# Sorting all tokens into one region per expert: 85 expert tiles become 71, and the tiles wait for every scatter

## Chip, cores and metric

One core of one Trainium2 chip. The metric is the device time of one execution in microseconds; all tensors are float32. The whole program is one launch.

## What is computed

A transformer layer on x of shape (16, 256, 128), 4096 tokens of width 128:

- x + attention(layernorm(x)): 16 heads of width 8, rotary positions, softmax over 256 keys in each of 16 batches, output projection with bias.
- x + ffn(layernorm(x)): a shared expert and 8 routed experts, hidden width 256, all of the form (silu(t W1) * (t W3)) W2.

The routing is what this change touches:

```
gates = sigmoid(xf @ Wg)
vals, idx = top_k(gates, 2)
vals = vals / vals.sum(-1)
w = zeros((T, 8)).at[arange(T)[:, None], idx].add(vals)
shared = silu(xf @ Ws1) * (xf @ Ws3) @ Ws2
h = silu(einsum('td,edf->tef', xf, We1)) * einsum('td,edf->tef', xf, We3)
routed = einsum('tef,efd,te->td', h, We2, w)
out = (shared + routed) / 3
```

So each token goes to 2 of 8 experts: 8192 rows of expert work, 64 full tiles of 128 rows and what padding adds.

## The kernel before

**Attention.** A software pipeline over 16 batches, iterations i = -2 to 17. Iteration i makes Q, K and V of batch i + 2 (front), the row maxima of batch i + 1 (`unit` on TensorE, L1075, reduced on VectorE by `reduce`, L795), the scores, exponentials and values of batch i, the output and residual of batch i - 1, and second norm and gate logits of batch i - 2. TensorE's order is written out by hand: unit(u) needs the reduce of unit u - 2, since two PSUM banks alternate. VectorE, ScalarE (one `exp_head` for each head, L513) and GpSimd have lists of their own that follow it. GpSimd does the square roots of the norms (`root`, L353 to L361), the sum of the rotated halves, the low parts and the padded keys (L417, L420); from iteration 14 on there is no front work.

**Routing.** Batches are in three groups, `GB = (6, 6, 4)`. For a group VectorE picks the two best experts (`route_top`), normalises their gates (`route_weights`), TensorE counts with two small matmuls (`count_routes`), VectorE makes prefix sums (`route_counts`), the first tile of each expert (`route_starts`), the slot of each row (`route_slots`) and the expert of each tile (`route_owners`). Each operation waits for the one before by a semaphore (`step`). Group 0 is routed in iteration 14 (`ROUTE_AT`), group 1 in 15 and 16, group 2 in the shared stage and among the tiles. A group has 2 * tiles + 7 slots, since each expert's last tile of the group may be partly filled: 31 + 31 + 23 = 85 tiles.

**Scatter.** GpSimd sends each normed row twice, to its two slots in DRAM: 64 indirect DMAs (L373) of 128 rows, 512 bytes a row. 8 of group 0 stand in iteration 15, 4 in iteration 16, the rest behind the last root. The regions are zeroed before (ZERO_AT, L297), since padded rows are computed too.

**Shared chunks and tiles.** After the attention TensorE does `SH1 = 3` of the 8 chunks of 512 tokens of the shared expert (`shared_up` L1295 and L1297, `shared_down` L1309; VectorE multiplies in `shared`, L946, and adds in `residual`, L955). Then come the tiles: SyncE loads three tiles at a time from DRAM (L316) into two buffers, when the scatters of their group have landed; TensorE transposes a tile (`tokens_T`, L1322), ScalarE copies it, VectorE copies the expert's up weights (`weights`, L988), TensorE does `tile_up` (L1337) and `tile_down` (L1349), ScalarE applies silu (L625) and copies the result (L633), SyncE saves three tiles at a time (L322). The two are ordered by hand: in each turn of TensorE's loop the transpose of tile i + 2, the up of tile i, the down of tile i - 2. The other five shared chunks follow.

**Gather and combine.** GpSimd fetches each token's two result rows (64 indirect DMAs, L389), a group when all its tiles are saved. VectorE adds them, weighted, to X (`combine`, L966, four operations for each of 16 halves of a chunk), ten halves among the tiles (`COMBINE_AT`), the rest with the last chunks. SyncE stores each chunk (L340).

## Time and profile before

| | before |
|---|---|
| median of 3 runs | 518.07 us (517.69 to 519.23) |
| the profiled execution: its time, its span | 517.29 us, 515.5 us |
| TensorE matmul busy | 476.6 us (92%) |
| VectorE busy | 374.8 us (73%) |
| ScalarE busy | 300.4 us (58%) |
| GpSimd busy | 346.2 us (67%) |
| mean granted TensorE clock | 0.96 of full |

The span is from the first to the last instruction; the execution's own time is 1.8 us more. Times in the rows are us from the start of the span. A row of the order of time gives start, duration, engine, line, operation, what it writes and reads, a count when like ones are merged, and in brackets how long the engine was idle ahead of it and what ended that. "issue" stands where nothing in the profile ended it. PE is TensorE, DVE VectorE, ACT ScalarE, POOL GpSimd, SP SyncE.

### The profile page before, as it was taken

What the parts mean: (1) busy time and instruction counts of PE and PEld (TensorE: products, weight loads), DVE (VectorE), ACT (ScalarE), POOL (GpSimd) and SP (SyncE); (2) the same over time, 40 slices, a digit from 0 to 9 for tenths busy, and PEclk for the clock granted to TensorE, in tenths of its full rate; (3) what the DMA queues carried; (4) which work ended last, traced back from release to release, by engine and by line L of the source; (5) the groups of instructions that cost most, each with busy time, mean ns of one, the idle gap of its engine ahead of it and who ended that gap; (6) DMA issues with size and microseconds to landing.
All of it is one profiled execution on the core that took longest, in us unless ns stands there. A gap on an engine that the chain in (4) does not pass through costs nothing. (4 is left out here: it accounts for less than half of the span.)

```text
span 515.5 us, 11910 instructions
## 1 busy us (share of the span) xinstructions
PE 476.6 (92%) x3711; PEld 376.1 (73%) x3711; DVE 374.8 (73%) x919; ACT 300.4 (58%) x738; POOL 346.2 (67%) x567
## 2 busy tenths in 40 slices
PE   4589999999999999999999699598999999999994
PEld 3346777777777777777777466357999999999663
DVE  5388688888888788887888888246766568767446
ACT  2115668767776886787687468333555555555310
POOL 4695887688678767777885406777777277067771
PEclk9659999999999999999999899789999999999998
DMA  5442154323223322634232001113444455344532
GB/s 156 100 105 53 41 173 139 91 64 96 58 70 75 94 60 59 208 95 125 65 71 52 18 2 40 40 53 97 132 143 134 123 139 141 91 133 124 153 94 76
DMA packets 55917, 48.73 MB, mean 95 GB/s; under 512 B 7345, under 2 KB 50481, under 8 KB 55857
## 3 DMA queue, kind: packets, MB, share of 16 engines
q1 hardware_dynamic: 51760, 39.58, 28.4%
q0 software_dynamic: 4096, 8.40, 5.6%
q8 instruction: 32, 0.52, 0.5%
q14 instruction: 29, 0.23, 0.1%
HBM read 16.36 MB, written 17.43 MB: 66 GB/s over the span
## 5 line engine op out<-in xcount | busy, mean ns | idle before, releaser
L795 DVE TENSOR_REDUCE MX<-ps 128x2 f32<-128x512 f32 x256 | 169.4, 686 | 48.1 <-PE ps L1075 45.8
L513 ACT ACTIVATE PR<-ps 128x512 f32<-128x512 f32 x256 | 147.6, 601 | 65.1 <-PE ps L1093 63.5
L1075 PE MATMUL ps<-KZ,QK 96*128 96x512 f32 x256 | 119.3, 472 | 12.5 <-DVE MX L795 7.9
L1093 PE MATMUL ps<-QK,KZ 128*128 128x256 f32 x512 | 114.2, 307 | 0.5 <-ACT PR L513 0.4
L1093 PEld LDWEIGHTS ps<-QK,KZ 128*128 128x128 f32 x512 | 91.1, 191 | 29.9 <-issue 18.1
L389 POOL DMA_INDIRECT PR<-ys,SLOT x64 | 63.3, 990 | 42.8 <-DMA ys<-late 23.3
L1337 PE MATMUL ps<-tok,VX 128*128 128x128 f32 x680 | 90.0, 275 | 2.1 <-DVE VX L988 2.0
L420 POOL TENSOR_SCALAR KZ<-QK,cst 128x256 fp32r<-128x256 f32 x192 | 89.4, 488 | 0.0
L1337 PEld LDWEIGHTS ps<-tok,VX 128*128 128x128 f32 x680 | 82.6, 192 | 2.8 <-DVE VX L988 2.8
L373 POOL DMA_INDIRECT xs<-XN,SLOT x64 | 63.1, 986 | 19.5 <-issue 19.5
L1044 PE MATMUL ps<-PR,VX 128*32 128x256 f32 x1024 | 74.2, 385 | 1.3 <-ACT PR L513 0.9
L1075 PEld LDWEIGHTS ps<-KZ,QK 96*128 96x128 f32 x256 | 50.6, 199 | 29.9 <-issue 12.4
L417 POOL TENSOR_TENSOR KZ<-QK,cst 128x256 fp32r<-128x256 f32 x64 | 39.7, 620 | 33.7 <-DMA QK<-HL 33.7
L625 ACT ACTIVATE VX<-ps 128x256 f32<-128x256 f32 x85 | 32.7, 385 | 50.6 <-PE ps L1337 46.0
L988 DVE COPY VX<-up_raw 128x512 f32 x85 | 39.0, 459 | 28.3 <-issue 16.4
L1349 PE MATMUL ps<-dn_raw,VX 128*128 x340 | 51.9, 276 | 0.3 <-DVE VX L978 0.3
L1044 PEld LDWEIGHTS ps<-PR,VX 128*32 128x32 f32 x1024 | 31.3, 109 | 24.1 <-issue 11.1
L1349 PEld LDWEIGHTS ps<-dn_raw,VX 128*128 128x128 f32 x340 | 44.7, 192 | 0.5 <-issue 0.5
L978 DVE TENSOR_TENSOR VX<-VX,ps 128x256 f32<-128x256 f32 x85 | 35.6, 419 | 12.0 <-ACT VX L625 10.3
L1100 PE MATMUL ps<-late,wraw 128*128 128x256 f32 x128 | 35.9, 408 | 2.2 <-ACT late L501 2.2
L406 POOL TENSOR_TENSOR rcs<-rcs 128x512 f32<-128x512 f32 x16 | 20.4, 1272 | 19.3 <-DVE rcs L807 19.3
L1100 PEld LDWEIGHTS ps<-late,wraw 128*128 128x128 f32 x128 | 26.0, 205 | 6.8 <-ACT late L501 2.9
(118 smaller groups left out, 636.6 us busy)
## 6 DMA issues: line engine op xcount, KB each, us to landing
QK<-HL SPq DMA_DIRECT2D x192, 64.0 KB, 2.0
HL<-xs SPq DMA_DIRECT2D x27, 192.0 KB
ys<-late SPq DMA_DIRECT2D x27, 192.0 KB
xs<-XF SPq DMA_DIRECT2D x8, 512.0 KB, 3.5
up_raw<-in_w_up SPq DMA_DIRECT2D x9, 256.0 KB, 2.9
out<-X SPq DMA_DIRECT2D x8, 256.0 KB, 2.9
QK<-QK SPq DMA_DIRECT2D x16, 96.0 KB, 2.2
xs<-XF SPq DMA_DIRECT2D x3, 448.0 KB, 3.9
```

Source lines behind the costliest of these rows:

```text
L373: pool.indirect_dma_start(out=xs[g][:, :], in_=XN2[:, t, :], in_offset=None, out_offset=bass.IndirectOffsetOnAxis(ap=SLOT[:, t, k:k + 1].b ...
L389: pool.indirect_dma_start(out=Y[:, t % NY, k, :], out_offset=None, in_=ys[g][:, :], in_offset=bass.IndirectOffsetOnAxis(ap=SLOT[:, t, k:k ...
L417: pool.tensor_tensor(KZ[:, pf, g, 0, :], QK[:, pf, 1, g, :].bitcast(F32), mask(g, 0).broadcast_to([P, S]), op=ALU.mult)
L420: last = pool.tensor_scalar(KZ[:, pf, g, j, :], QK[:, pf, 1, g, :].bitcast(F32), mask(g, j), 1.0, ALU.mult, ALU.mult)
L513: act.activation(PR[:, h % 8, :, :], ps[:, SB + (pb + h) % 3, :].rearrange("p (a t) -> p a t", a=TT), ACT.Exp, scale=SCALE).then_inc(ex_ok, 1)
L795: dve.tensor_reduce(MX[:, qt, 2 * hp:2 * hp + 2], ps[:, SA + u % 2, :].rearrange("p (h k) -> p h k", h=2), op=ALU.max, axis=AX.X).then_inc ...
L1044: last = mm(ps[32 * j:32 * j + 32, PU, (g % 2) * S:(g % 2 + 1) * S], VX[:, pb, kt, G * g + j, :], PR[:, (G * g + j) % 8, kt, :], start=kt ...
L1075: mm(ps[:, SA + u % 2, :], QK[0:KA, pa, 0, g, qt * P:(qt + 1) * P], KZ[0:KA, pa, g, j:j + 2, :], start=True, stop=True).then_inc(sa_ok, 1)
L1093: last = mm(ps[:, SB + (pb + h) % 3, kt * S:(kt + 1) * S], KZ[:, pb, g, j, kt * P:(kt + 1) * P], QK[:, pb, 0, g, :], start=True, stop=True)
L1100: last = mm(ps[:, PM + bank_, s * S:(s + 1) * S], w, xnT[:, :], start=True, stop=True)
L1337: last = mm(ps[:, UP + i % NUP, q * P:(q + 1) * P], WB[i % 3][:, q * P:(q + 1) * P], XT[:, i % 3, :], start=True, stop=True)
L1349: last = mm(ps[:, TD + i % NTD, 0:D], THID[:, i % 3, v * P:(v + 1) * P], dn_flat[:, bass.ds((e + 1) * (FH * D) + v * D, D)], start=v == 0, ...
```

## The change

- The groups of batches become (8, 5, 3). A token row is written to one region for its expert, in the order of arrival over all three groups (`NEXT` carries the next free row of each expert on). A region is REGION rows long, in one DRAM tensor.
- Routing of group 0 is cut into pieces placed in iterations 10 to 13; group 1 is routed in iteration 15, group 2 in the shared stage.
- Tiles are cut from the regions: 57 full ones, then 14 that hold the rest (SLOTS). Their experts and first rows are listed by VectorE in EID and TOFF: the first list after shared chunk 2, the second among the tiles (i = 6 to 15). Only the ends of the regions are cleared, by eight DMAs at load 40 (`clear_tails`).
- SyncE loads one tile at a time, into a ring of 16, from a row that it reads from TOFF. The first load waits for the scatters of all groups.
- A row carries a 129th word, the number of its result row (2 * token + k). GpSimd adds 1 to it between the scatters of k = 0 and those of k = 1 (`second_ids`), after waiting for the former to land. 13 scatters are placed in iteration 14, 8 in 15, 5 in 16.
- GpSimd sends each tile's results back by that number (`rows_back`, 71 indirect DMAs), for the last 14 tiles with a place past the end for empty rows (`back_rows` on VectorE). The gather is then plain: SyncE fetches a chunk with one DMA of 512 KB (`fetch`), when all tiles are back.
- `SH1 = 5`: five shared chunks stand ahead of the tiles, three behind. All combines come after the tiles.

```diff
-GB = (6, 6, 4)
+GB = (8, 5, 3)
 NG = len(GB)
 GT = tuple(b * TT for b in GB)
 GT0 = tuple(sum(GT[:g]) for g in range(NG))
 GTX = max(GT)
-SLOTS = tuple(2 * t + NE - 1 for t in GT)
-SLOT0 = tuple(sum(SLOTS[:g]) for g in range(NG))
+SLOTS = (2 * NT - (NE - 1), 2 * (NE - 1))
+SLOT0 = (0, SLOTS[0])
 SLX = max(SLOTS)
 NTILES = sum(SLOTS)
-TILE_GROUP = [g for g in range(NG) for _ in range(SLOTS[g])]
-TRI = 3
...
-SH1 = 3
-EARLY = 5
+W = D + 1
+NOWHERE = 1 << 20
+T = NT * P
+REGION = T + P
+ZROWS = SLOTS[1] * P
+XROWS = ZROWS + NE * REGION
+RING = 16
+SH1 = 5
...
+            def load(i):
+
+                if i in SLOT0:
+                    sp.wait_ge(list_ok, SLOT0.index(i) + 1)
+                if i == 0:
+                    for g in range(NG):
+                        for k in range(2):
+                            sp.wait_ge(sc_st[g][k], 16 * GT[g])
+                if i >= RING:
+                    sp.wait_ge(ys_st[i % RING], 16 * (i // RING))
+                row = sp.value_load(TOFF[0:1, i:i + 1], min_val=0, max_val=XROWS - P)
+                sp.dma_start(XS[:, i % RING, :], xs[bass.ds(row, P), :]).then_inc(xs_ld[i % RING], 16)
+
+            def clear_tails(i):
+
+                sp.wait_ge(tail_ok, 1)
+                for n in range(RING):
+                    sp.wait_ge(xs_ld[n], 16 * len(range(n, i, RING)))
+                for e in range(NE):
+                    row = sp.value_load(TAIL[0:1, e:e + 1], min_val=0, max_val=XROWS - P)
+                    sp.dma_start(xs[bass.ds(row, P), :], ZT[:, :]).then_inc(tail_st, 16)
+                sp.wait_ge(tail_st, 16 * NE)
 
             for g in range(G):
                 sp.wait_ge(qk_ok[g], 16 * STACKS * NB)
...
+            sp.wait_ge(sb_ok, NB * H)
+            for i in range(NTILES):
+                if i == TAILS_AT:
+                    clear_tails(i)
+                load(i)
+
+            def fetch(c):
+
+                if c == 0:
+                    sp.wait_ge(pv_ok, NB * G)
+                    for n in range(RING):
+                        sp.wait_ge(ys_st[n], 16 * len(range(n, NTILES, RING)))
+                if c * CT >= NY:
+                    sp.wait_ge(cb_ok, 2 * (c - NY // CT) + 2)
+                at = c * CT % NY
+                sp.dma_start(Y[:, at:at + CT, :, :], ys_v[:, c * CT:(c + 1) * CT, :, :]).then_inc(y_ld[c], 16)
 
             def store(c):
-                if SH1 <= c < EARLY:
-                    sp.wait_ge(yr_ok, c + 1)
-                else:
-                    sp.wait_ge(cb_ok, 2 * c + 2)
+                sp.wait_ge(cb_ok, 2 * c + 2)
                 sp.dma_start(out_v[:, c * CT:(c + 1) * CT, :], X[:, c * CT:(c + 1) * CT, :]).then_inc(out_ok, 16)
 
+            for c in range(NY // CT):
+                fetch(c)
             for c in range(NCH):
                 store(c)
+                if c + NY // CT < NCH:
+                    fetch(c + NY // CT)
             sp.wait_ge(out_ok, 16 * NCH)
 
...
+            def scatter(g, k, lo, hi):
+
+                if lo == 0 and k == 0:
+                    pool.wait_ge(slot_ok, g + 1)
+                    pool.wait_ge(xn2_ok, sum(GB[:g + 1]))
+                    pool.wait_ge(zero_st, 16 * len(ZERO_PARTS))
+                for t in range(GT0[g] + lo, GT0[g] + hi):
+                    pool.indirect_dma_start(
+                        out=xs[:, :], in_=XN2[:, t, :], in_offset=None,
+                        out_offset=bass.IndirectOffsetOnAxis(ap=SLOT[:, t, k:k + 1].bitcast(mybir.dt.uint32), axis=0),
+                    ).then_inc(sc_st[g][k], 16)
+
+            def second_ids(g):
+
+                pool.wait_ge(sc_st[g][0], 16 * GT[g])
+                lo, hi = GT0[g], GT0[g] + GT[g]
+                pool.tensor_scalar(XN2_ID[:, lo:hi, D], cst[:, C_ID + lo:C_ID + hi], 1.0, None, ALU.add).then_inc(id_ok, 1)
+                pool.wait_ge(id_ok, g + 1)
+
+            def rows_back(i):
+
+                pool.wait_ge(tde_ok, i + 1)
+                pool.wait_ge(xs_ld[i % RING], 16 * (i // RING + 1))
+                row = XS_ID[:, i % RING, D:D + 1]
+                n = i - SLOT0[1]
+                if n >= 0:
+                    pool.wait_ge(back_ok, n + 1)
+                    row = BACK[:, n:n + 1].bitcast(mybir.dt.uint32)
                 pool.indirect_dma_start(
-                    out=xs[g][:, :], in_=XN2[:, t, :], in_offset=None,
-                    out_offset=bass.IndirectOffsetOnAxis(ap=SLOT[:, t, k:k + 1].bitcast(mybir.dt.uint32), axis=0),
-                ).then_inc(sc_st[g], 16)
...
-                pool.indirect_dma_start(
...
-                    in_offset=bass.IndirectOffsetOnAxis(ap=SLOT[:, t, k:k + 1].bitcast(mybir.dt.uint32), axis=0),
...
+                    out=ys[:, :], in_=YS[:, i % RING, :], in_offset=None,
+                    out_offset=bass.IndirectOffsetOnAxis(ap=row, axis=0),
+                ).then_inc(ys_st[i % RING], 16)
 
...
-                if NB - 1 <= i <= NB:
-                    if i == NB - 1:
...
-                    for n in range(8) if i == NB - 1 else range(8, 12):
-                        scatter(0, n)
+                if i == NB - 2:
+                    scatter(0, 0, 0, 13)
+                if i == NB - 1:
+                    scatter(0, 0, 13, GT[0])
+                    second_ids(0)
+                    scatter(0, 1, 0, 5)
+                if i == NB:
+                    scatter(0, 1, 5, 10)
...
+            scatter(0, 1, 10, GT[0])
+            scatter(1, 0, 0, GT[1])
+            second_ids(1)
+            scatter(1, 1, 0, GT[1])
+            scatter(2, 0, 0, GT[2])
+            second_ids(2)
+            scatter(2, 1, 0, GT[2])
+            for i in range(NTILES):
+                rows_back(i)
 
...
+                if i == ROUTE_AT:
+                    route_gates(0)
+                if i == ROUTE_AT + 1:
+                    route_first_best(0, 0)
+                if i == ROUTE_AT + 2:
+                    route_first_best(0, 1)
+                    route_both(0)
+                if i == ROUTE_AT + 3:
+                    route_sums(0, range(2, TURNS[0]))
+                if i == NB - 1:
                     dve.wait_ge(lo_ok, NB)
                     dve.wait_ge(hi_ok, NB)
-                if routing is not None:
-                    route_top(routing)
-                if routing == 0:
-                    route_weights(routing)
+                    route_top(1)
                 if i == NB:
-                    dve.wait_ge(pv_ok, (NB - 2) * G)
-                    route_starts(1)
-                    route_slots(1)
-                    route_owners(1)
+                    route_next(1)
+                    route_weights(0)
+                    route_weights(1)
...
+                if i == ROUTE_AT:
+                    route_best(0, 0)
+                if i == ROUTE_AT + 1:
+                    route_best(0, 1)
+                if i == ROUTE_AT + 3:
+                    route_places(0)
...
-                if routing == 1:
-                    route_weights(routing)
-                if routing is not None:
-                    route_counts(routing, ROUTE_BANK[routing])
+                if i == ROUTE_AT + 2:
+                    route_counts(0, PM)
+                if i == NB - 1:
+                    route_counts(1, SA)
+                    route_sums(1, range(TURNS[1]))
+                    route_places(1)
+                    route_slots(1)
                 if more:
...
-                if routing == 0:
-                    dve.wait_ge(pv_ok, (NB - 2) * G)
-                    route_starts(0)
+                if i == ROUTE_AT + 2:
+                    route_sums(0, range(2))
+                if i == ROUTE_AT + 3:
                     route_slots(0)
-                    route_owners(0)
+                    route_next(0)
 
             run(iteration)
 
...
-            route_weights(2)
+            residual(0)
             route_counts(2, RM)
+            route_sums(2, range(TURNS[2]))
+            route_places(2)
+            route_slots(2)
+            route_next(2)
             for c in range(2, SH1):
-                residual(c - 2)
                 shared(c)
-            residual(SH1 - 2)
+                residual(c - 1)
+                if c == 2:
+                    tiles_ready(0)
+                    tiles_from()
+                    tile_experts(0)
+                    tile_rows(0)
             residual(SH1 - 1)
             weights(0)
             weights(1)
...
                 if i + 2 < NTILES:
                     weights(i + 2)
                 hidden(i)
-                if i == 4:
-                    route_starts(2)
-                if i == 7:
-                    route_slots(2)
-                if i == 10:
-                    route_owners(2)
-                if i in COMBINE_AT:
-                    combine(COMBINE_AT.index(i) // 2, COMBINE_AT.index(i) % 2)
+                if i >= SLOT0[1]:
+                    back_rows(i)
+                if i == 6:
+                    tiles_ready(1)
+                if i == 9:
+                    tiles_from()
+                if i == 12:
+                    tile_experts(1)
+                if i == 15:
+                    tile_rows(1)
+                if i == 18:
+                    route_weights(2)
+            READY_AT = ((), (0,), (1, 2), (3, 4), (5, ))[:NCH - SH1]
+            READY = sum(len(n) for n in READY_AT)
             for c in range(SH1, NCH):
                 shared(c)
                 if c > SH1:
                     residual(c - 1)
-                if c > EARLY:
-                    combine(c - 1, 0)
-                    combine(c - 1, 1)
+                for d in READY_AT[c - SH1]:
+                    combine(d, 0)
+                    combine(d, 1)
...
```

The functions of the new lists are `route_next`, `tiles_ready`, `tiles_from`, `tile_experts` and `tile_rows`; they are some 18 small operations a list, all on one partition:

```diff
+            def tiles_ready(h):
+                if h == 0:
+                    dve.memset(USED[:, :], 0.0)
+                filled = lists[0:1, 0:NE * NT].rearrange("p (e k) -> p e k", e=NE)
+                full = cst[0:1, C_FULL:C_FULL + NT].rearrange("p (o k) -> p o k", o=1)
+                dve.memset(fresh[:, 0:lead], 0.0)
+                dve.memset(ends[:, 0:lead], 0.0)
+                step(dve.scalar_tensor_tensor(whole, NEXT[0:1, :], 0.0 if h else 1.0 - P, base[0:1, :],
+                                              op0=ALU.add, op1=ALU.subtract))
+                step(dve.tensor_tensor(filled, whole.rearrange("p (e o) -> p e o", o=1).broadcast_to([1, NE, NT]),
+                                       full.broadcast_to([1, NE, NT]), op=ALU.is_gt))
+                step(dve.tensor_reduce(whole, filled, op=ALU.add, axis=AX.X))
+                step(dve.tensor_tensor(fresh[:, lead:], whole, USED[:, :], op=ALU.subtract))
+            def tiles_from():
+                for k, (a, b) in enumerate(((fresh, ends), (ends, fresh), (fresh, ends))):
+                    step(dve.tensor_tensor(b[:, lead:], a[:, lead:], a[:, lead - (1 << k):lead + NE - (1 << k)], op=ALU.add))
+                step(dve.tensor_tensor(offset, USED[:, :], starts, op=ALU.subtract))
+                step(dve.scalar_tensor_tensor(offset, offset, float(P), base[0:1, :], op0=ALU.mult, op1=ALU.add))
+            def list_views(h):
+                n = SLOTS[h]
+                past, hot = [lists[0:1, k * n * NE:(k + 1) * n * NE].rearrange("p (j e) -> p j e", j=n) for k in range(2)]
+                return n, past, hot, slice(SLOT0[h], SLOT0[h] + n)
+            def tile_experts(h):
+                n, past, hot, rows = list_views(h)
+                number = cst[0:1, C_SLOT:C_SLOT + n].rearrange("p (j o) -> p j o", o=1).broadcast_to([1, n, NE])
+                step(dve.tensor_tensor(past, number, ends[:, lead:].rearrange("p (o e) -> p o e", o=1)
+                                       .broadcast_to([1, n, NE]), op=ALU.is_ge))
+                step(dve.tensor_tensor(hot, number, starts.rearrange("p (o e) -> p o e", o=1)
+                                       .broadcast_to([1, n, NE]), op=ALU.is_ge))
+                step(dve.tensor_reduce(line[:, 0:n], past, op=ALU.add, axis=AX.X))
+                step(dve.tensor_scalar(EID[:, rows], line[:, 0:n], float(NE - 1), None, ALU.min))
+            def tile_rows(h):
+                n, past, hot, rows = list_views(h)
+                step(dve.tensor_tensor(hot, hot, past, op=ALU.subtract))
+                step(dve.tensor_reduce(whole, hot.rearrange("p j e -> p e j"), op=ALU.add, axis=AX.X))
+                step(dve.tensor_tensor(USED[:, :], USED[:, :], whole, op=ALU.add))
+                step(dve.tensor_tensor(hot, hot, offset.rearrange("p (o e) -> p o e", o=1).broadcast_to([1, n, NE]),
+                                       op=ALU.mult))
+                step(dve.tensor_reduce(line[:, 0:n], hot, op=ALU.add, axis=AX.X))
+                dve.scalar_tensor_tensor(TOFF[:, rows], cst[0:1, C_SLOT:C_SLOT + n], float(P), line[:, 0:n],
+                                         op0=ALU.mult, op1=ALU.add).then_inc(list_ok, 1)
```

## Rows read from the trace of the kernel before

**Rows 1.** The page's chain that ended last, by line of the kernel.
```profile
PE ps L1337 13%; PE ps L1349 6%; PE ps L1295 3%; PE ps L1297 3%; PE ps L1309 2%; PE ps L1322 2%; PE ps L1044 2%; PE ps L1093 2%; DMA HL<-xs 1%; DVE X L966 1%; PE ps L1075 1%; PE ps L1106 1%; DVE MX L795 0%; DVE VX L988 0%; DVE X L955 0%
```

**Rows 2.** Busy time by stretch; header: columns. After POOL: granted clock, DMA share, GB/s.
```profile
core 0: us, PE busy (x) PEld busy (x) DVE busy (x) ACT busy (x) POOL busy (x), PEclk, DMA share, GB/s
265.20:283.00 17.80, 17.73 (x155) 13.39 (x151) 14.74 (x29) 12.81 (x27) 11.39 (x22) 1.00 0.20 45
282.90:306.10 23.20, 18.09 (x145) 13.12 (x142) 19.33 (x52) 11.75 (x24) 6.03 (x15) 0.93 0.06 13
334.90:340.80 5.90, 5.90 (x9) 2.55 (x10) 0.69 (x1) 2.27 (x4) 4.56 (x5) 0.59 0.17 56
356.10:482.10 126.00, 124.56 (x1103) 123.44 (x1104) 84.67 (x226) 69.94 (x251) 79.24 (x80) 1.00 0.45 126
```

**Rows 3.** Order of time, iteration 14, VectorE's routing and TensorE behind it.
```profile
285.64 0.20 DVE L691 TENSOR_SCALAR rcs<-GE 128x96 f32<-128x96 f32 x1
...
290.82 0.18 DVE L712 SCALAR_TENSOR_TENSOR GW<-GW,rcs 128x24 f32<-128x24 f32 x1
...
291.88 0.66 PE L1075 MATMUL ps<-KZ,QK 96*128 96x512 f32 x1 [4.42 <-DVE MX L795]
```

**Rows 4.** Order of time, VectorE in a steady iteration.
```profile
251.47 1.29 DVE L795 TENSOR_REDUCE MX<-ps 128x2 f32<-128x512 f32 x2 [1.14 <-PE ps L1075]
...
258.01 2.07 DVE L795 TENSOR_REDUCE MX<-ps 128x2 f32<-128x512 f32 x3 [0.97 <-PE ps L1075]
```

**Rows 5.** Order of time, GpSimd: end of a root (L361), and scatters (L373).
```profile
288.89 0.20 POOL L361 TENSOR_TENSOR nbias<-nbias,rstd 128x2 f32<-128x2 f32 x1
...
313.16 1.27 POOL L373 DMA_INDIRECT xs<-XN,SLOT  x1 [0.64 <-issue]
...
322.36 0.96 POOL L373 DMA_INDIRECT xs<-XN,SLOT  x1 [0.30 <-issue]
...
324.57 0.20 POOL L361 TENSOR_TENSOR nbias<-nbias,rstd 128x2 f32<-128x2 f32 x1
...
346.04 0.96 POOL L373 DMA_INDIRECT xs<-XN,SLOT  x1 [0.30 <-issue]
...
356.14 0.96 POOL L373 DMA_INDIRECT xs<-XN,SLOT  x1 [0.30 <-issue]
...
397.78 0.96 POOL L373 DMA_INDIRECT xs<-XN,SLOT  x1 [0.30 <-issue]
```

**Rows 6.** Group and landing of the scatter's line: busy us, mean ns, idle before.
```profile
L373 POOL DMA_INDIRECT xs<-XN,SLOT x64 | 63.1, 986 | 19.5 <-issue 19.5
...
DMA to landing us min/median/max: 2.2/2.2/3.6
```

**Rows 7.** Order of time, SyncE: its first tile loads, merged.
```profile
348.35 11.88 SPq L316 DMA_DIRECT2D HL<-xs  x4
```

**Rows 8.** DMA issues: size of one, median us from issue to landing.
```profile
QK<-HL SPq DMA_DIRECT2D x192, 64.0 KB, 2.0
...
xs<-XF SPq DMA_DIRECT2D x8, 512.0 KB, 3.5
```

**Rows 9.** Order of time, VectorE: one operation of a tile list.
```profile
309.80 0.40 DVE L778 TENSOR_TENSOR VX<-cst,VX 1x248 f32<-1x248 f32 x1
```

**Rows 10.** Order of time, TensorE: first and last tile.
```profile
356.12 1.16 PE L1337 MATMUL ps<-tok,VX 128*128 128x128 f32 x8 [1.66 <-DVE VX L988]
...
479.05 1.06 PE L1337 MATMUL ps<-tok,VX 128*128 128x128 f32 x8
...
481.31 0.71 PE L1349 MATMUL ps<-dn_raw,VX 128*128 x4 [0.30 <-DVE VX L978]
```

**Rows 11.** Waits in the tile stretch: us in total, times, longest.
```profile
DVE VX L988 <- issue: 16.4, 45, 0.9
```

**Rows 12.** Order of time, VectorE behind the tiles: residuals, last two combines.
```profile
490.98 0.69 DVE L955 TENSOR_TENSOR X<-ps,X 128x512 f32<-128x512 f32 x1 [0.47 <-PE ps L1309]
...
496.20 0.69 DVE L955 TENSOR_TENSOR X<-ps,X 128x512 f32<-128x512 f32 x1 [0.48 <-PE ps L1309]
...
510.45 2.31 DVE L966 SCALAR_TENSOR_TENSOR X<-PR,GW,X 128x128 f32<-128x128 f32 x8
```

308 lines of the change are left out of this document (136 added, 172 removed).

## The prediction

> **What bounds the kernel now.** I read the chain of waits first. It is nearly all TensorE: the two lines of the expert tiles (L1337, L1349) lead it, the shared chunks (L1295, L1297, L1309) follow, and indirect DMAs do not appear at all [rows 1]. The busy times by stretch then say where TensorE is not full [rows 2]. A steady attention iteration takes 17.8 us and is 17.7 us busy. The stretch of iteration 14 takes 23.2 us with 18.1 us of work. The tile stretch, 126 us, is 124.6 us busy. So there are two places to gain: fewer tiles, and the loss in iteration 14. I looked at that loss in the order of time: VectorE does the routing of group 0 in one piece from 285.64 to 291.00, and TensorE's next maxima unit comes after a gap of 4.42 us, at a lower clock (0.66 us for one unit) [rows 3]. Iteration 14 has no front work; the excess is about 8 us by my count (23 us against some 15).
>
> Before, GpSimd is off the path, because a group's tiles start when that group's own scatters have landed. The change asks for all 64.
>
> **Part 1: routing of group 0 in small pieces.** In steady iterations VectorE waits 1.14 us after reduce(1) and 0.97 us after reduce(7) [rows 4]. The pieces (2 to 3 operations, about 0.9 to 1.3 us each) are put there, so four of them cost next to nothing. Counts (1.2 us, behind a TensorE count), two turns of the sums (0.6) and, at the end of iteration 13, the slots and NEXT (1.6) do not sit in a gap. I take 1 us of delay up to iteration 14 and 1 us after it; bounds 0 and 4. About 6 us of the old excess is gone from TensorE's attention. What is late next is not TensorE but the scatter queue.
>
> **Part 2: the scatter queue on GpSimd.** GpSimd comes free in iteration 14, after the root of batch 12, at 289.1 [rows 5]. Nothing allows a scatter sooner: the code places the first 13 in that iteration. With 1 us of delay and the 0.64 us of issue that stand before a first scatter, the queue starts at 290.7. One scatter occupies 0.96 us and 0.30 us follows before the next: eight periods from 346.04 to 356.14 are 1.263 us each, and 32 from 356.14 to 397.78, beside the tiles' weight copies, 1.301 us each [rows 5]. The mean over all 64 is 0.986 busy and 0.305 idle [rows 6]. I take 1.27 us. On the same queue are three roots (323.3 to 324.8, so 1.45 us each) and three waits for landed scatters ahead of second_ids. A scatter lands 2.2 us after it starts [rows 6], 0.9 us beyond its period; with the add, its semaphore and the renewed issue I take 1.7 us a wait, bounds 1.2 and 3.2 (landing at the maximum 3.6). Sum: 63 x 1.27 = 80.0, roots 4.3, waits 5.1; the last scatter starts at 290.7 + 89.4 = 380.1 and lands at 382.3. A row is now 516 bytes instead of 512; no row shows that, bounds 0 and the 1.4 us of the largest landing, and I take 0, as the size is nearly that of the rows seen.
>
> Before, the 24th scatter started at 346.04, and SyncE issued the first tile load at 348.35 [rows 5, 7]. Now SyncE waits for everything, reads TOFF and loads. 64 KB DMAs land in 2.0 us [rows 8]; with 0.6 for the register and the issue, the rows are in SBUF at 385.1. Transpose, ScalarE's copy and the first L1337 follow at 385.8.
>
> **What covers it.** The shared stage started at 334.9; now the root of batch 15 stands behind five scatters and ends at about 330 instead of 331.9, so it starts some 2 us earlier. Three chunks took 19.3 us; two more at 5.22 us each (490.98 to 496.20 is one chunk) [rows 12] end near 363. The tile lists (18 single-partition operations; the shown one of 248 elements is 0.40 us [rows 9], the new ones have up to 456) take 8 us, so 363 to 371. TensorE then idles for 15 to 22 us. This is the step that decides: first tile 385.8 instead of 356.1 [rows 10], 29.7 us later.
>
> After such an idle time TensorE restarts at the lower level. The stretch 334.9 to 340.8 was granted 0.59, and took 5.9 us for what then takes 3.44 [rows 2], a loss of 2.5 us. I take 2.4, bounds 0 and 5.
>
> **Part 3: 71 tiles instead of 85.** The first started at 356.12; the last began its L1337 at 479.05 and TensorE was done at 482.02 [rows 10]: 125.9 us for 85, of which 1.9 are stalls, and 1.449 us a clean tile. 14 tiles less are 20.3 us. XS now has 16 buffers, which takes away two small load stalls (1 us); the second list (5.8 us of VectorE in five places instead of 3.5 in three) gives back 0.5, bounds 0 and 3. From the first L1337 to the last L1349: 104.9 us, plus 2.4 for the clock. TensorE ends the tiles at 493.1. The eight tail DMAs and their wait (about 8 us on SyncE) stand at load 40, when some 13 tiles are loaded ahead, 19 us of cover; uncovered, they cost 8 us. back_rows adds one small VectorE operation to 14 tiles, in its idle time. The combines leave the tile stage; VectorE there was not limiting (84.7 of 126).
>
> GpSimd now sends each tile back: 1.26 to 1.30 us against 1.449, so it keeps up. The trace bears on this at one point: 32 scatters beside about 29 weight copies took 1.301 against 1.263 us. The Trainium skill, SBUF — State Buffer, section "SBUF: two separate sides", says that VectorE's fp32 SBUF-to-SBUF copy locks GpSimd out while it writes descriptors. If each of the 0.43 us copies were added in full, a period would be 1.69 us and the tile phase 17 us longer; by the rows the lock costs 0.04 us, and nothing here.
>
> **Part 4: the tail.** Before, the end came 33.5 us after the last tile, with five chunks (26 us) and few combines. Now, from TensorE's end T: residual(5) ends at T + 9.7, as its counterpart did (491.67) [rows 12]. By then the last tile's copy (0.4), its scatter (0.3 + 2.2), SyncE (0.4) and the first 512 KB fetch (3.5 [rows 8]) are in at T + 6.8: no wait. combine(0) to T + 12.0, hidden(7) to 13.7, residual(6) at 14.9, two combines to 19.5, residual(7) 20.2, five combines at 2.31 us [rows 12] to 31.9, last store 2.7 (512.76 to 515.5): T + 34.6, 1.1 us more than before. The fetches of chunks 4 to 7 are each issued over 7 us ahead of use. Bounds 33 (combines slightly closer) and 40 (the four fetches landing together).
>
> **Sum.** 493.1 + 34.6 = 527.7 against the span of 515.5: first tile +29.7, clock +2.4, tiles -21.0, tail +1.1. The profiled execution took 517.3 in all, so 529.5; the median, 518.07, lies 0.8 above it. I say 530, 2.3% slower. The term bounds give about 522 and, not all at once, 541.
>
> **The rivals.**
> - Faster: the scatters flow with less room between them. If the 0.30 us between issues went (64 x 0.30 = 19 us), the queue would end before the shared chunks, the first tile would start at 371 without an idle time, and the run would be 511 to 513. For it: the profile calls this idle time "issue", not a wait. Against: all 128 indirect DMAs show it. It decides below a period of 1.09 us, where the run equals that before. 8%.
> - SyncE or GpSimd paces the tiles. Each load now has its own register read. VectorE's counterpart shows 0.36 us of issue before a copy (16.4 over 45) [rows 11]; SyncE's issue is 0.36 to 0.6. That gives 0.8 to 1.2 us; at 1.6 us the 55 tiles after the ring add 8 us: 538. The same if GpSimd's three waits bring it over 1.449. 14%.
> - The wait moves to the lists: tiles start when list_ok comes, not the scatters. Only if both are later than 385; VectorE would have to lose 14 us. Time about 530 or more. 3%.
> - The gain and the wait cancel (517 to 519): the queue starts or drains 10 us sooner for mixed reasons. 3%.
>
> **Numbers.** The forecast, tiles held by the scatter queue and nothing else new, has 72%: 524 to 537 by itself. With the paced cases the range becomes 521 to 540. A measurement of this kernel can tell about 0.3% from no change. Faster 0.08, same 0.03, slower 0.89.
>
> **What would show it.** Scatters without a gap from about 291 to 380 at 1.27 us; TensorE idle before the first tile transpose, released by a DMA of xs; first L1337 near 386; 71 tiles at 1.449 us; iteration 14 near 15 us; VectorE alone at the end, with combines back to back. It is wrong if TensorE's gap before the tiles is under 5 us, if scatters take another period, or if tiles come slower than 1.46 us.

## The result, and the profile of the changed kernel

The changed kernel took 541.25 us (median of 4 runs, 540.98 to 541.4) against 518.65 us (517.69 to 520.16) for the kernel before on the same chip: ratio 1.0432, 95% interval 1.0404 to 1.046. It is slower, as forecast, but by 4.3% and not 2.3%, and outside the range of 521 to 540 us. The profiled execution spans 539.4 us; the forecast's sum for the span was 527.7. The 11.7 us between the two are what has to be explained.

The chain of waits of the changed kernel. GpSimd, absent in [rows 1], now holds as much of it as TensorE, led by the scatters (L404):

```profile
PE 15%; POOL 13%; issue 8%; DVE 4%; DMA 3%; SPq 2%; ACT 0%; POOLq 0%; DVEq 0%; ACTq 0%
POOL xs L404 8%; PE ps L1464 5%; POOL ys L425 4%; PE ps L1476 3%; DVE X L1076 3%; PE ps L1222 1%; DMA xs<-XN,SLOT 1%; PE ps L1173 1%; DMA KZ<-xs 1%; PE ps L1424 1%; PE ps L1426 1%; PE ps L1204 1%; PE ps L1449 1%; PE ps L1438 1%; SPq L338 1%
```

Busy time by stretch of the changed kernel, columns as in [rows 2]:

```profile
363.00:372.00 9.00, 8.32 (x24) 4.48 (x24) 3.07 (x6) 1.20 (x2) 6.87 (x8) 0.67 0.16 55
372.00:384.00 12.00, 0.00 (x0) 0.00 (x0) 0.22 (x1) 0.00 (x0) 8.19 (x10) 0.66 0.13 45
...
388.00:396.00 8.00, 4.58 (x19) 3.89 (x19) 0.69 (x1) 0.83 (x3) 0.00 (x0) 0.50 0.24 54
396.00:400.00 4.00, 3.22 (x16) 3.22 (x17) 1.70 (x4) 0.55 (x2) 0.00 (x0) 0.54 0.26 62
400.00:505.00 105.00, 102.22 (x907) 101.19 (x906) 63.05 (x176) 57.73 (x207) 67.89 (x69) 1.00 0.31 88
```

TensorE does nothing from 372 to 388 us; GpSimd scatters until 386. The work behind it begins at a granted clock of 0.50, the lower level (1.2 GHz), and is back at 2.4 GHz only at about 400 us.

GpSimd of the changed kernel in order of time: the end of the last root, the first scatter and the last one (they answer to [rows 5]):

```profile
294.08 0.20 POOL L388 TENSOR_TENSOR nbias<-nbias,rstd 128x2 f32<-128x2 f32 x1
294.99 1.23 POOL L404 DMA_INDIRECT xs<-XN,SLOT  x1 [0.71 <-issue]
...
384.77 0.97 POOL L404 DMA_INDIRECT xs<-XN,SLOT  x1 [0.31 <-issue]
```

The queue is 89.8 us long, against 89.4 worked out. But it starts at 294.99 instead of 290.7.

TensorE from its idle time to the first tile (answers to the first of [rows 10]):

```profile
390.16 0.48 PE L1449 MATMUL ps<-cst,KZ 128*128 128x128 f32 x1 [18.67 <-DMA KZ<-xs]
...
391.61 3.62 PE L1438 MATMUL ps<-dn_raw,VX 128*128 128x128 f32 x16
...
396.78 2.07 PE L1464 MATMUL ps<-tok,VX 128*128 128x128 f32 x8 [1.33 <-DVE VX L1102]
```

VectorE in the same stretch: the residual of chunk 4, then the first weight copy:

```profile
395.27 0.69 DVE L1066 TENSOR_TENSOR X<-ps,X 128x512 f32<-128x512 f32 x1 [23.05 <-PE ps L1438]
396.30 0.43 DVE L1102 COPY VX<-up_raw 128x512 f32 x1 [0.34 <-issue]
```

From the first transpose (L1449) to the first tile's product (L1464) pass 6.6 us, not 0.7. Between them stand the 16 matmuls of shared_down(4) (L1438), which were issued behind tokens_T(0) and (1) and so had waited all the idle time, here 3.62 us long at the lower clock; then VectorE's residual, which had waited 23.05 us for them, ahead of the first copy of weights.

SyncE in the tile stage, loads (L330) and clears (L339), merged (the last line holds the first six loads behind the clears):

```profile
388.21 51.92 SPq L330 DMA_DIRECT2D KZ<-xs  x40
442.81 8.65 SPq L339 DMA_DIRECT2D xs<-ZT  x8
453.79 6.11 SPq L330 DMA_DIRECT2D KZ<-xs  x6
```

TensorE at the same time:

```profile
452.03 1.06 PE L1464 MATMUL ps<-tok,VX 128*128 128x128 f32 x8
...
455.72 0.33 PE L1449 MATMUL ps<-cst,KZ 128*128 128x128 f32 x1 [2.19 <-DMA KZ<-xs]
455.88 1.06 PE L1464 MATMUL ps<-tok,VX 128*128 128x128 f32 x8
```

One tile comes after 3.85 us instead of 1.45: SyncE's stop of 13.6 us (last load before it at 440.1, next at 453.8) outlasted the tiles that lay loaded, and 2.4 us are lost. Most other tiles follow each other at 1.449 us. Five intervals between 409 and 426 us, where VectorE also makes the second tile list, are longer, by 1.1 us in all (the forecast gave 0.5 for that list).

VectorE at the end (answers to [rows 12]); TensorE's last tile_down ended at T = 505.13:

```profile
514.63 2.30 DVE L1076 SCALAR_TENSOR_TENSOR X<-PR,GW,X 128x128 f32<-128x128 f32 x8
...
525.02 11.70 DVE L1076 SCALAR_TENSOR_TENSOR X<-PR,GW,X 128x128 f32<-128x128 f32 x40
```

The last 40 operations run back to back and the end comes at T + 34.3, forecast T + 34.6.

**The account of the 11.7 us**: first transpose 390.16 instead of 385.1, +5.1 (4.3 of it from the start of the queue); transpose to first tile +5.9; tile stage 108.35 instead of 107.3, +1.0 (the clears alone are +2.4; the lower clock cost the first three tiles 1.2 us, 4.92 against 3.72 in experiment 9, where 2.4 had been allowed); tail -0.3.

**Why the queue starts late.** VectorE's operation on the maxima that writes MHL comes once in an iteration and serves as a mark. In the kernel before the last four distances ahead of iteration 14 are 17.83, 17.84, 17.50 and 17.75 us (marks 212.09 to 283.01). In the changed kernel they are 19.27, 19.30, 18.31 and 18.28 us, 4.2 us more: 2.9 in iterations 10 and 11 together, 0.8 in iteration 12, 0.5 in iteration 13. The mark ahead of iteration 10 was already 0.7 us later in this execution, so the mark of 283.01 comes at 287.95. The marks at both ends of iteration 13 of the changed kernel (the next is at 304.76):

```profile
269.67 0.18 DVE L958 TENSOR_SCALAR MHL<-MX 128x32 fp32r<-128x32 f32 x1
287.95 0.36 DVE L958 TENSOR_SCALAR MHL<-MX 128x32 fp32r<-128x32 f32 x1
```

Order of time, VectorE and GpSimd, iteration 11 of the changed kernel, and behind the dots one comparison of iteration 12:

```profile
241.67 1.29 POOL L447 TENSOR_TENSOR HL<-rcs,HL 128x512 fp32r<-128x512 f32 x1 [0.74 <-ACT HL L559]
241.68 1.43 DVE L744 TENSOR_TENSOR XF<-XF,GW 128x128 f32<-128x128 f32 x1
242.91 0.78 POOL L435 TENSOR_TENSOR X<-X,brow 128x256 f32<-128x256 f32 x1
243.14 0.70 DVE L745 TENSOR_TENSOR XF<-XF,cst 128x128 f32<-128x128 f32 x1
...
254.69 0.29 DVE L752 TENSOR_TENSOR XF<-cst,XF 128x128 f32<-128x128 f32 x1
```

A comparison of this size takes 0.29 us elsewhere (254.69) and 1.43 us where GpSimd runs an operation of 1.29 us, and the product behind it takes 0.70 beside one of 0.78; each ends about when GpSimd's does. GpSimd loses nothing. The pieces behind reduce(7) meet GpSimd there in all three iterations that have one: 10, 11 and 13 (one operation of 1.32 us at 279.43).

TensorE's units of maxima (L1204), set against those of the kernel before, say where an iteration loses its time. In iteration 10 they come 0.70 us later than before at its start and 0.78 later behind the piece at reduce(1), so that piece costs next to nothing. The first unit that waits for the piece behind reduce(7) comes 2.10 us later; in the kernel before and in the changed one:

```profile
223.21 0.48 PE L1075 MATMUL ps<-KZ,QK 96*128 96x512 f32 x1
```

```profile
225.31 0.50 PE L1204 MATMUL ps<-KZ,QK 96*128 96x512 f32 x1 [1.09 <-DVE MX L895]
```

So 1.3 of the 1.44 us of iteration 10 arise behind reduce(7), beside GpSimd. Iteration 13 loses its 0.5 us at the same place, iteration 12 its 0.8 behind reduce(11), where the counts stand. Without the meeting, the piece of 2.5 us behind reduce(7) would be about 1.0 us long (an estimate from the 0.28, 0.31 and 0.29 us of its three operations in experiment 5), as long as the 0.97 us that were free there [rows 4]. The Trainium skill, SBUF — State Buffer, section "SBUF: two separate sides", describes the port that VectorE and GpSimd share as an exclusive lock, which one holds while the other waits. I had used that rule only for what VectorE does to GpSimd's scatters; these rows agree with it in the other direction (1.43 us against 0.29).

### The profile page after: what moved, and what is told of

Same layout as the page of the kernel before. It is cut to its first block and busy times, and to the rows that moved or that the text cites. A ratio compares the mean times of both kernels' runs of the same rounds, so it can differ in the third digit from the quotient of the medians.

```text
span 539.4 us, 11848 instructions
## 1 busy us (share of the span) xinstructions
PE 463.4 (86%) x3529; PEld 359.6 (67%) x3529; DVE 375.4 (70%) x922; ACT 289.3 (54%) x696; POOL 354.0 (66%) x579
## 5 line engine op out<-in xcount | busy, mean ns | idle before, releaser
L1204 PE MATMUL ps<-KZ,QK 96*128 96x512 f32 x256 | 119.0, 471 | 11.3 <-DVE MX L895 6.1
L1222 PEld LDWEIGHTS ps<-QK,KZ 128*128 128x128 f32 x512 | 90.0, 190 | 29.4 <-issue 18.5
L456 POOL TENSOR_SCALAR KZ<-QK,cst 128x256 fp32r<-128x256 f32 x192 | 89.4, 485 | 0.0
L425 POOL DMA_INDIRECT ys<-PR,KZ x57 | 56.7, 995 | 45.8 <-ACT PR L668 43.6
L1464 PE MATMUL ps<-tok,VX 128*128 128x128 f32 x568 | 76.7, 279 | 1.7 <-DVE VX L1102 1.7
L404 POOL DMA_INDIRECT xs<-XN,SLOT x64 | 62.7, 979 | 19.4 <-issue 18.2
L1464 PEld LDWEIGHTS ps<-tok,VX 128*128 128x128 f32 x568 | 70.3, 195 | 2.6 <-DVE VX L1102 2.5
L1204 PEld LDWEIGHTS ps<-KZ,QK 96*128 96x128 f32 x256 | 50.4, 197 | 29.2 <-DVE MX L895 17.8
L661 ACT ACTIVATE VX<-ps 128x256 f32<-128x256 f32 x71 | 27.3, 384 | 44.4 <-PE ps L1464 43.1
L1102 DVE COPY VX<-up_raw 128x512 f32 x71 | 30.9, 435 | 26.0 <-issue 18.1
L1476 PE MATMUL ps<-dn_raw,VX 128*128 x284 | 43.4, 276 | 0.3 <-DVE VX L1092 0.3
L1092 DVE TENSOR_TENSOR VX<-VX,ps 128x256 f32<-128x256 f32 x71 | 29.7, 419 | 17.0 <-ACT VX L661 16.9
L1449 PE MATMUL ps<-cst,KZ 128*128 128x128 f32 x71 | 20.1, 283 | 21.6 <-DMA KZ<-xs 21.6
L1476 PEld LDWEIGHTS ps<-dn_raw,VX 128*128 128x128 f32 x284 | 37.3, 192 | 0.6 <-issue 0.4
```

Source lines behind the costliest of these rows:

```text
L404: pool.indirect_dma_start(out=xs[:, :], in_=XN2[:, t, :], in_offset=None, out_offset=bass.IndirectOffsetOnAxis(ap=SLOT[:, t, k:k + 1].bitc ...
L425: pool.indirect_dma_start(out=ys[:, :], in_=YS[:, i % RING, :], in_offset=None, out_offset=bass.IndirectOffsetOnAxis(ap=row, axis=0),).the ...
L456: last = pool.tensor_scalar(KZ[:, pf, g, j, :], QK[:, pf, 1, g, :].bitcast(F32), mask(g, j), 1.0, ALU.mult, ALU.mult)
L1204: mm(ps[:, SA + u % 2, :], QK[0:KA, pa, 0, g, qt * P:(qt + 1) * P], KZ[0:KA, pa, g, j:j + 2, :], start=True, stop=True).then_inc(sa_ok, 1)
L1222: last = mm(ps[:, SB + (pb + h) % 3, kt * S:(kt + 1) * S], KZ[:, pb, g, j, kt * P:(kt + 1) * P], QK[:, pb, 0, g, :], start=True, stop=True)
L1464: last = mm(ps[:, UP + i % NUP, q * P:(q + 1) * P], WB[i % 3][:, q * P:(q + 1) * P], XT[:, i % 3, :], start=True, stop=True)
```

## The experiments

Each kernel is the changed one with the edit shown, if nothing else is said. Ratios are to the kernel before, in the same series on the same chip. A profiled execution can lie above the median of its series (541.01 us against 537.42 in 2), so lengths and distances are read from the profiles, and gains from the ratios. The absolute times of single profiles shift by up to 1.9 us before 90 us (the mark that is at 87.2 us in the kernel before lies between 86.8 and 88.7 over all of them), so small differences of absolute times are not read. Later distances of marks repeat within 0.1 us in the iterations ahead of the first routing piece, but for one of 18.2 us in each of two profiles.

**1. shared_down(4) ahead of the first two transposes**

```diff
+            shared_down(SH1 - 1)
             tokens_T(0)
             tokens_T(1)
-            shared_down(SH1 - 1)
```

> The order of TensorE is changed at one place: the down projection of shared chunk 4 stands ahead of the first two tile transposes instead of behind them. Reading A (the transposes wait for the scatters, and the down projection, VectorE's residual and the first two weight copies are queued behind them): in the changed kernel the first transpose was at 390.16 and the first L1464 at 396.78, 6.6 us later; with the down projection done in the idle time that becomes about 1.0 us, and the time falls by 5 to 6 us, to about 536. Reading B (the 6.6 us is the restart of TensorE at the lower clock and the list read): nothing changes, 541.

536.12 us, ratio 1.0354 (1.0321 to 1.0386): 0.0078 less than the changed kernel's ratio, some 4 us. TensorE in the order of time:

```profile
390.44 0.48 PE L1449 MATMUL ps<-cst,KZ 128*128 128x128 f32 x1 [18.05 <-DMA KZ<-xs]
...
393.06 1.93 PE L1464 MATMUL ps<-tok,VX 128*128 128x128 f32 x8
```

Transpose to tile is 2.6 us instead of 6.6 (about 1.0 had been expected). The position behind the transposes is a cause. Of the 3.7 us by which the first tile is earlier, the profiled execution ends 2.4 earlier: the lower clock now falls on the tiles (1.93 us for a unit that takes 1.06).

**2. Seven shared chunks ahead of the tiles, one behind**

```diff
-SH1 = 5
+SH1 = 7
```

> SH1 is 7 instead of 5: seven shared chunks ahead of the tiles, one behind. Reading A (the scatter queue sets the first tile, TensorE idles 18.7 us before it): two more chunks of 5.2 us each go into the idle time, which falls to about 8 us; the first transpose stays at 390; behind the tiles 10.4 us of TensorE work are gone, and the end is set by the fetch (7 us) and eight combines (18.5 us) on VectorE, about T + 28 instead of T + 34: 535 to 537. Reading B (five chunks ahead are what delays the tiles): the first tile comes 10 us later and the time rises or stays.

537.42 us, ratio 1.038 (1.0346 to 1.0414), some 2.7 us less, with an interval that touches that of the changed kernel. TensorE's idle time ahead of the first transpose falls from 18.67 to 8.24 us, but the first tile does not move (397.63 against 396.78): the queue sets it. The end comes at T + 30.3 instead of T + 34.3, so 10.4 us of moved chunks shorten the tail by only 4. VectorE's last group says why:

```profile
517.47 18.76 DVE L1076 SCALAR_TENSOR_TENSOR X<-PR,GW,X 128x128 f32<-128x128 f32 x64 [0.98 <-DMA PR<-ys]
```

All 64 combine operations stand bare behind the last rows: with one chunk behind the tiles (here) or none (12) the tail is 30.3 us. The 4 us are also not all gained, because the tile stage is 2.7 us longer here (111.1). The wait at the clears is 3.32 us instead of 2.19, and the second unit behind it takes 1.91 us instead of 1.06: the lower clock came back after that wait.

**3. 7 us of other work in GpSimd's queue, ahead of group 2's scatters**

```diff
             scatter(1, 1, 0, GT[1])
+            pool.wait_ge(sb_ok, NB * H)
+            pool.memset(kz[:, 0, :], 0.0)
+            pool.memset(kz[:, 2, :], 0.0)
             scatter(2, 0, 0, GT[2])
```

> Two fills of a dead buffer (4096 words a partition each, about 3.6 to 4 us each by the kernel's own 1024-word fill of 0.97 us) are put into GpSimd's queue ahead of the scatters of group 2; nothing else changes and no result uses them. Reading A (GpSimd's queue of scatters sets the first tile): first transpose and end are later by the fills' whole time, 7 to 8 us: about 549. Reading B (something else, the lists or the shared chunks, sets it): under 1 us.

545.46 us, ratio 1.0545 (1.0513 to 1.0576). TensorE's first transpose:

```profile
396.49 0.47 PE L1452 MATMUL ps<-cst,KZ 128*128 128x128 f32 x1 [25.41 <-DMA KZ<-xs]
```

First to last scatter is 96.8 us instead of 89.8, the idle time 25.41 instead of 18.67. The delay comes through in the first transpose; 5.9 us of it (0.0113 of 518, interval about 4 to 7.5) stand in the time, against the 7 to 8 expected.

**4. The same 7 us in the kernel before**, behind group 0's scatters; the edit is the same three lines and one that names the buffer.

> The kernel before, with the same two fills (7.0 us) in GpSimd's queue, behind the scatters of group 0. In the changed kernel the same 7 us came through in full. Reading A (before, a group's scatters have 15 us and more of slack, because tiles need only their own group's): under 1 us, 518. Reading B (GpSimd was on the path before too): 524 or more.

518.2 us, ratio 0.9987 (0.9965 to 1.0009): nothing. With 3, this shows that it is the wait for all rows, not the scatters as such, that puts these scatters on the path. A delay ahead of group 0's own scatters was not tried in the kernel before.

**5. Both halves of a routing piece behind reduce(1)**

```diff
                     route_gates(0)
+                    route_best(0, 0)
...
                     route_first_best(0, 0)
+                    route_best(0, 1)
...
-                if i == ROUTE_AT:
-                    route_best(0, 0)
-                if i == ROUTE_AT + 1:
-                    route_best(0, 1)
```

> The two route_best pieces of group 0 move from behind reduce(7), where GpSimd makes the low parts, to behind reduce(1), beside the other piece of their iterations. Reading A (VectorE's operations with two SBUF inputs wait there for GpSimd's running operation: 1.43 us instead of 0.29): the same operations take 0.3 to 0.7 us, the lateness of iterations 10 and 11 falls from 1.45 us each to 0.3 to 0.9, the first scatter starts 1 to 2 us earlier and the time is 540. Reading B (the pieces are simply longer than the gaps): a piece of 2.2 us behind reduce(1), where 1.1 us are free, costs as much or more; no gain, or up to 1 us slower.

538.0 us, ratio 1.0393 (1.0361 to 1.0424), an interval that overlaps the changed kernel's, so by the time alone nothing is settled. The distances of marks are sharper: 18.76 and 18.94 us in the two iterations, against 19.2 to 19.9 and 19.1 to 19.4 in all eight kernels whose pieces are unchanged, the changed one among them. VectorE in iteration 10 with the edit:

```profile
216.56 0.31 DVE L744 TENSOR_TENSOR XF<-XF,GW 128x128 f32<-128x128 f32 x1
...
223.53 2.07 DVE L895 TENSOR_REDUCE MX<-ps 128x2 f32<-128x512 f32 x3 [0.97 <-PE ps L1202]
```

The comparison is back at 0.31 us, and behind reduce(7) VectorE has its 0.97 us of room again, so the loss there is gone. In its place the two pieces, some 2.3 us together, stand in the one gap of 1.14 us behind reduce(1) [rows 4], and TensorE's units lose 0.9 us up to reduce(4). The edit trades a loss of 1.3 us beside GpSimd for one of 0.9 to 1.1 in a crowded gap; its net of 0.9 us over two iterations is not what the meeting costs. One piece in each gap and no meeting was not tried with these pieces.

**6. Repeated operations in the two pieces behind reduce(7)**

```diff
                 step(dve.tensor_reduce(GW[:, rows_of(g), k], gate, op=ALU.max, axis=AX.X))
+                if g == 0:
+                    for _ in range(4):
+                        if k == 0:
+                            step(dve.tensor_tensor(hot, gate, GW[...], op=ALU.is_equal))
+                        else:
+                            step(dve.tensor_scalar(hot, gate, 1.0, None, ALU.mult))
```

> The changed kernel with four operations more in each of the two pieces that stand behind reduce(7): in iteration 9 the comparison of the gates with their maximum (two inputs from SBUF) four times more, in iteration 10 a product of the gates with 1.0 (one input from SBUF, same 128x128 fp32) four times more, each ahead of the piece's own comparison. Theory A (VectorE's operations with two SBUF inputs stand still while GpSimd runs one of its own with two SBUF inputs, and only then): of the five comparisons those that begin beside GpSimd's 1.29 us operation take about 1.4 us together with its rest, the others 0.29 each; the products with one input take 0.33 or less each also beside GpSimd. Rival B (the 1.43 us belongs to the operation itself, its broadcast input or its place behind a reduction over GW): every comparison takes about 1.4 us, or each first one behind a reduction. Rival C (the one-input products wait for GpSimd too): one of them takes 1 us or more. Time: 2 to 4 us above the changed kernel, as the added operations delay iteration 10's and 11's start and so the first scatter.

The two pieces stand in iterations 10 and 11; the expectation counts one too few.

545.45 us, ratio 1.0517 (1.05 to 1.0535). The added lines' operations: duration in ns, least/median/most, and when:

```profile
L747 DVE TENSOR_TENSOR XF<-XF,GW x4: 291/496/1409, 222.5 to 225.0; 128x128 f32<-128x128 f32 x4
...
L749 DVE TENSOR_SCALAR XF<-XF x4: 226/443/1268, 244.4 to 246.6; 128x128 f32<-128x128 f32 x4
```

The comparison that follows them, and GpSimd beside them, in the order of time:

```profile
222.44 1.28 POOL L447 TENSOR_TENSOR HL<-rcs,HL 128x512 fp32r<-128x512 f32 x1 [0.74 <-ACT HL L559]
222.46 1.41 DVE L747 TENSOR_TENSOR XF<-XF,GW 128x128 f32<-128x128 f32 x1
...
223.68 0.77 POOL L435 TENSOR_TENSOR X<-X,brow 128x256 f32<-128x256 f32 x1
...
225.29 0.29 DVE L750 TENSOR_TENSOR XF<-XF,GW 128x128 f32<-128x128 f32 x1
```

The same comparison takes 1.41 us while GpSimd runs and 0.29 once it is done, so neither the operation nor its place behind the reduction is slow: rival B falls. My theory A missed in its second half, and rival C holds: a product with one input from SBUF took 1.27 us beside GpSimd's and 0.23 at least. The times of the four show the rest: only the first products are slow, while GpSimd's operations of 1.28 us (from 244.27) and 0.73 run. TensorE felt it: it waited 2.38 us for a maximum of VectorE where it had waited 1.09. The first scatter came at 300.3 instead of 295.0 and the time was 4.2 us longer (545.45 against 541.25, over two series): a second view of the start of the queue coming through.

**7. Group 2's first scatters ahead of the second ids of group 1**

```diff
             scatter(1, 0, 0, GT[1])
+            scatter(2, 0, 0, GT[2])
             second_ids(1)
             scatter(1, 1, 0, GT[1])
-            scatter(2, 0, 0, GT[2])
             second_ids(2)
```

> The k = 0 scatters of group 2 stand ahead of the id add and the k = 1 scatters of group 1, so that the two last waits for landed scatters have long been met. Reading A (each wait costs GpSimd 1.7 us of its queue, and the queue sets the first tile): the last scatter starts 2 to 2.5 us earlier, 539. Reading B (the queue's DMAs, not GpSimd's issue, are the limit, so that the waits only absorb a backlog): nothing changes.

537.59 us, ratio 1.0358 (1.0331 to 1.0386). GpSimd's adds of ids wait for landed scatters in the changed kernel:

```profile
355.51 0.28 POOL L413 TENSOR_SCALAR XN<-cst 128x10 int32<-128x10 f32 x1 [1.42 <-DMA xs<-XN,SLOT]
...
377.80 0.24 POOL L413 TENSOR_SCALAR XN<-cst 128x6 int32<-128x6 f32 x1 [1.40 <-DMA xs<-XN,SLOT]
```

and do not with the edit (the other add is at 360.99, without a wait too):

```profile
374.06 0.26 POOL L413 TENSOR_SCALAR XN<-cst 128x6 int32<-128x6 f32 x1
...
393.19 1.16 PE L1464 MATMUL ps<-tok,VX 128*128 128x128 f32 x8 [1.34 <-DVE VX L1102]
```

The queue is 87.1 us long, 2.65 less, as reading A had it. The time is some 3.8 us less by the ratio, more than the 2 to 2.5 expected; in this execution the first scatter was also 1.1 us earlier. The first tile's unit ran at 1.16 us where the changed kernel took 2.07: the higher clock was back sooner after the idle time, which can't be traced to the edit.

**8. The clears at load 17 instead of 40** (TAILS_AT = 17)

> The eight clearing DMAs stand before load 17 instead of load 40, when the ring of 16 has just been filled and tile 17 is 23 us away. Reading A (the gap of 2.2 us ahead of one transpose at 455.7 is SyncE's clearing, not hidden at load 40 because the ring runs only some ten tiles ahead): the gap is gone, T comes 2.4 us earlier, 539. Reading B (the gap is DMA contention of that moment): it appears again near the same time.

541.03 us, ratio 1.0418 (1.0395 to 1.044), no change, so reading A missed. The gap at 455 us is gone, and there is one of 1.24 us at 421.79: SyncE stopped from 407.2 to 419.92. That tile comes 2.91 us after the one before it, so 1.5 us are lost there instead of 2.4. The stop costs where it stands, early or late, because the ring's lead is shorter than the stop in both places.

**9. The clears ahead of the first load**

```diff
+            clear_tails(0)
             for i in range(NTILES):
-                if i == TAILS_AT:
-                    clear_tails(i)
                 load(i)
```

> The changed kernel with the eight clearing DMAs of the tails issued by SyncE ahead of its first tile load instead of between two loads in the tile stage; same rows cleared. Theory A (SyncE stands idle ahead of the first load, and the gap of 2.2 us ahead of a tile's transpose at 455 us is the clearing's whole cost): no gap at 455 us, first tile unmoved, 538.5 to 539.5 us against 541.2. Rival B (the DMAs beside the scatters delay the last scatter's landing and the first tile by 1 us or more): 540 to 542. Rival C (the gap is of something else, a catch-up of SyncE's queue that stays): no change.

The waits for earlier loads in `clear_tails` are dropped too; with no load ahead of it they would wait for nothing.

536.89 us, ratio 1.0348 (1.032 to 1.0375): 4.4 us less, more than the 2.4 expected. The gap at 455 us is gone. 2.4 us are that gap. In the profiled execution the rest is an earlier first scatter (293.76, within the spread of executions) and a first tile at the higher clock (1.16 us); that neither is an effect of the edit is not shown.

**10. shared_down(4) first, and TensorE kept busy through its idle time** by 20 products that nobody reads, 17.33 us in all; they are no part of the reference:

```diff
+            shared_down(SH1 - 1)
+            pe.wait_ge(rv_ok, NG)
+            for _ in range(20):
+                mm(ps[:, RM, :], up_raw[:, 0, 0:P], XF[:, 0:CH], start=True, stop=True)
             tokens_T(0)
             tokens_T(1)
-            shared_down(SH1 - 1)
```

> As down_first, and 20 matmuls into an unused PSUM bank (17 us at full clock, results unused) fill TensorE's idle time ahead of the first transpose. Reading A (the idle TensorE restarts at the lower clock, which costs its first tiles 1.5 to 2.5 us): the first L1464 takes 1.06 us instead of 1.93, and the time is 2 us under down_first, about 534. Reading B (the first tiles are slow for want of loaded rows): no change of the total.

539.35 us, ratio 1.0365 (1.0322 to 1.0407), not to be told from that of experiment 1 (1.0354). TensorE:

```profile
373.24 17.33 PE L1492 MATMUL ps<-XF,up_raw 128*128 128x512 f32 x40
...
392.69 1.06 PE L1464 MATMUL ps<-tok,VX 128*128 128x128 f32 x8
...
452.99 0.47 PE L1449 MATMUL ps<-cst,KZ 128*128 128x128 f32 x1 [4.76 <-DMA KZ<-xs]
453.26 1.92 PE L1464 MATMUL ps<-tok,VX 128*128 128x128 f32 x8
...
456.03 1.91 PE L1464 MATMUL ps<-tok,VX 128*128 128x128 f32 x8
```

The clock term is real (1.06 us for the first unit instead of 1.93), but the tiles then reached the clears sooner and waited 4.76 us there instead of 2.62. Behind that longer wait two units ran at the lower clock (1.92 and 1.91 us; from 452 to 460 us 0.63 was granted, in 1 it was 1.00), some 2.2 us lost. The gain went into the longer wait, and the lower clock behind it took more than the products had saved.

**11. Routing in pieces alone, in the kernel before.** Group 0's routing is cut into the same pieces, one each behind reduce(1) of iterations 8 to 12, counts in 12, sums in 13, slots and owners in iteration 14. Since buffers are free at other times, the last five parts of the regions are zeroed in iterations 3 and 4 instead of 9 and 10, and the weights of group 0 are normalised in iteration 15. The rest is as before.

```diff
+                if i == NB - 8:
+                    route_gates(0)
+                if i == NB - 7:
+                    route_best(0, 0)
+                if i == NB - 6:
+                    route_first_best(0, 0)
...
-                if routing == 0:
-                    route_weights(routing)
```

> The kernel before, with only its group 0 routing cut into pieces that are issued between the reduces of iterations 8 to 14, instead of in one stretch behind reduce(7) of iteration 14; everything else of the routing, the lists per tile and the scatters stays. Theory A (the stall of iteration 14 is on the path and about 8 us long; the pieces cost VectorE and TensorE some 3 to 5 us over the iterations, as they did in the changed kernel): 513 to 515.5 us, VectorE's stall of iteration 14 gone and each of iterations 10 to 13 some 0.5 to 1.5 us longer. Rival B (the pieces cost as much as the stall): 517 to 519.5 us. Rival C (the list of the first tile comes later and is not ready when shared_down ends): above 520 us with TensorE idle ahead of the first tile.

514.99 us, ratio 0.9937 (0.9916 to 0.9959), in the range of theory A: 0.6% faster, and the one version here that is faster than the kernel before, so faster than both. TensorE's first tile (356.12 before):

```profile
353.79 1.16 PE L1387 MATMUL ps<-tok,VX 128*128 128x128 f32 x8 [1.44 <-DVE VX L1038]
```

The distances of its marks over iterations 10 to 13 are 17.85, 17.85, 18.31 and 17.79 us, so that the pieces cost far less than the 3 to 5 us of theory A: one piece an iteration behind reduce(1) cost nothing, and the counts and sums some 0.8 us. Iteration 14 shrank from 23.0 to 20.2 us, and not further, as slots and owners are still in it.

**12. All mended steps at once**: 1, 5, 7 and 9 together, all eight shared chunks ahead of the tiles, and one scatter ahead of the root of batch 12. It is what was mended here, not all that could be: the order of the tile list, for one, is as it was.

> The changed kernel with every mended step at once: shared_down(4) ahead of the first two tiles' transposes, the routing pieces behind one reduce an iteration, scatter(2,0) ahead of the second ids of list 1, the clearing DMAs ahead of the first load, all eight shared chunks ahead of the tiles. Theory A (what stays is the scatter queue on GpSimd, some 87 us from about 293; the pool rows of the tile stage then are the same, and the steps mended are worth 2.4, 3.2, 3.5 and 2.4 us alone, with the chunks 3 to 5): 521 to 527 us, first transpose at 384 to 386, TensorE idle less than 6 us ahead of it. Rival B (the chunks ahead put so much on VectorE that GpSimd's scatters and the first tile come later by what is saved): 530 to 536. Rival C (the tail loses its cover: with no shared chunk behind the last tile the combine of all rows is bare): tail of 35 us or more instead of 30, 528 to 533.

524.17 us, ratio 1.0117 (1.0096 to 1.0139), in the range of theory A. TensorE:

```profile
359.45 2.05 PE L1420 MATMUL ps<-XF,up_raw 128*128 128x512 f32 x2 [3.97 <-DVE VX L1056]
...
384.69 0.49 PE L1445 MATMUL ps<-cst,KZ 128*128 128x128 f32 x2
...
386.39 1.16 PE L1460 MATMUL ps<-tok,VX 128*128 128x128 f32 x8 [0.20 <-DVE VX L1099]
```

VectorE at the end, and the busy times of the tail:

```profile
499.77 18.76 DVE L1073 SCALAR_TENSOR_TENSOR X<-PR,GW,X 128x128 f32<-128x128 f32 x64 [9.55 <-issue]
```

```profile
491.00:521.30 30.30, 0.01 (x1) 0.00 (x0) 18.24 (x64) 0.28 (x1) 2.44 (x3) 0.55 0.68 214
```

TensorE no longer idles right ahead of the tiles, and yet the design is 1.2% behind. (It still waits 3.97 us at 359.45 for VectorE, which makes the first tile list. But the last scatter starts at 378.74, and in the changed kernel the first transpose came 5.4 us after the last scatter's start; by that estimate the rows are ready at 384.1, half a microsecond before TensorE takes them up, so removing that wait alone would gain little.) Against the kernel before, in the profiled spans: first tile 30.3 us later (386.39 against 356.12, 26 of it five chunks moved ahead, by 5.22 us each), tile stage 21.3 shorter (104.6 against 125.9), tail 3.2 shorter (30.3 against 33.5): 5.8 us, the difference of 521.3 and 515.5. The chunks that filled the old tail now fill the wait for the scatters, and the new tail holds the combine, 18.8 us of VectorE's work with TensorE idle.

## Why the prediction was right and wrong

- **Scatter queue on GpSimd sets the first tile**: right, and shown by 3 and 4. Its length, 89.4 worked out, 89.8 measured; waits 1.7 us each worked out, and the next scatter does start 1.6 to 1.7 us later than without one (1.4 of it idle time, the rest the add and its semaphore); 2.65 us came back when the idle time of two of them was avoided (7).
- **Part 1, "four of them cost next to nothing", 1 us up to iteration 14**: the first step that failed. It was 4.2 us; the term's upper bound was 4. The gaps were read rightly, but the pieces behind reduce(7) run there beside GpSimd and get longer: 1.3 us each in iterations 10 and 11 and 0.5 in iteration 13. The counts cost 0.8, and 0.3 are spread over the rest. The pieces behind reduce(1), away from GpSimd's long operations, did cost next to nothing, in the changed kernel and in 11. Iteration 14 took 16.8 us instead of 23.0 (near 15 was expected) and so ended 1.3 us sooner than before, but the scatter queue, which starts inside it, began 4.3 us later than worked out: 3.2 us by which the pieces exceeded the 1 us allowed, 0.7 by which this execution was late already, and 0.3 within iteration 14.
- **"Transpose, ScalarE's copy and the first L1337 follow" in 0.7 us**: the second step that failed, and the largest, 5.9 us. I did not look at what stands between the first transposes and the first tile on TensorE's queue, and what VectorE has ahead of its first weight copy. Of the 5.9 us 1.7 are the lower clock on shared_down(4). 1 gives 4 us back.
- **Eight clears under "19 us of cover"**: failed. The ring holds tiles only as far as it had been filled, and the wait for the loads to land is part of the stop: 12.7 to 13.6 us, against a real lead of some 11. It cost 2.4 us; 9 removes it, 8 shows that an earlier place doesn't.
- **Clock, 2.4 us**: near in size, but half of it stands elsewhere, ahead of the first tile: the first tile's unit lost 1.0 (2.07 against 1.06) and shared_down(4) 1.7 (3.62 against 1.95 for the 16 matmuls of chunk 3, at 369.54). Removing the loss by itself bought nothing while the clears stood behind it, and a wait of 4.76 us there brought the lower clock back (10).
- **Tiles at 1.449 us, loads and rows back keeping up; the lists not in the way**: right but for 0.6 us more at the second list. (The terms of part 3 as written add up to 105.1 us, where the sum has 104.9.) The paced-tiles rival did not occur.
- **Shared stage starts 2 us earlier**: wrong in sign; it started at 336.92 instead of 334.91 (TensorE waited 4.46 us for the last normalised rows instead of 2.14, as GpSimd's last root, behind its scatters, ended at 333.9 instead of 331.9). It cost nothing, under 18.67 us of idle time.
- **Tail T + 34.6**: right (34.3), and right in its parts: the residual of chunk 5 ended at T + 9.6 (9.7 worked out), that of chunk 6 at T + 14.8 (14.9). With fewer chunks behind the tiles it was 30.3 (2, 12).
- **The faster rival** (scatters without the 0.30 us between them) is refuted: 60 of them had 18.2 us of it.

The bounds of the terms had reached 541, and the range was closed at 540, as they would not all come at once. But the largest miss had no bound at all: it was an order of issue that the sum did not cost. That belongs in the sum as a step, not in a range.

Open: in 7 and 9 the first tile's unit ran at the higher clock (1.16 us) after idle times of 15.72 and 17.57 us, in the changed kernel, in 5 and in 2 at the lower (2.07 or 2.08 us) after 18.67, 18.59 and only 8.24, and in 3, 6 and 8 too, after 25.41, 18.53 and 19.58. What decides it was not tried by itself.

## What to carry to other kernels

A change that makes a stage wait for all of a slow queue costs the queue's full length from its first possible start, less only what can be moved under it; work moved there is gone from where it covered something else, so look at what the old place then shows bare. Where an engine will stand still, read its queue order and its partners' around the restart, instruction by instruction. Small work put in an engine's gap is free only while the gap is larger than the work as it runs there: here one piece away from GpSimd cost nothing (11), one that met GpSimd's operation in its gap cost 1.3 us, and two in one gap 0.9 to 1.1 (5). And a wait that is removed can come back further on: tiles that start sooner reach the next stop sooner (10).

## What the runs showed that I had not expected

- VectorE's fp32 operations from SBUF to SBUF wait until GpSimd's operation ends: 1.41 us against 0.29 with two inputs, 1.27 against 0.23 with one. VectorE's reductions from PSUM did not slow beside such operations (three in 1.97 us beside one of 1.27; 0.69 each elsewhere), and GpSimd's kept its 1.28 to 1.29 us.
- The reverse is small: beside VectorE's weight copies a row scattered back took 0.995 us of GpSimd (mean of 57), against 0.979 for one of the 64 scatters of the sort.
- 17.33 us of products that nobody needs kept the granted clock at 1.00 over the wait, and gave no time in the end. A wait of 4.76 us further on was followed by a granted clock of 0.63 over 8 us; after one of 2.62 us it stayed at 1.00.
- A 512 KB fetch of sorted rows landed in 4.1 us (median of 8), against 3.5 for the 512 KB writes of [rows 8].
